# A state-space block and neighbourhood attention on eight cores: the first three tiles fed directly, two units projected together, and a convolution moved between the tiles

## The chip, the cores and the metric

The kernel runs on all 8 cores of one Trainium2 chip. Each core computes two of the sixteen images and nothing passes between cores. The metric is device time in microseconds of the slowest core. A core has five engines: TensorE (PE: matmuls), VectorE (DVE), ScalarE (ACT), GpSimd (POOL) and SyncE (SP, which issues most transfers). Each has its own instruction list and waits on semaphores. TensorE reads SBUF and writes PSUM; GpSimd touches SBUF only.

## The reference, cut to what matters

For each image `x` of 96 channels and 32 by 32 pixels, first a group normalisation and then a block of three directions (the image, mirrored left to right, mirrored top to bottom). Each direction is a branch:

```python
def branch(xi):
    h = conv3x3(xi, conv1_w) + conv1_b          # 96 -> 32 channels
    xn = layernorm(sequence_of(h))              # 1024 positions, 32 channels
    xm, z = split(xn @ in_proj_w.T)             # 64 channels each
    xc = silu(causal_conv_of_4_taps(xm))
    dt, Bm, Cm = split(xc @ x_proj_w.T)         # 2, 16, 16
    dt = softplus(dt @ dt_proj_w.T + dt_proj_b) # 64 channels
    # for every channel d and state s, along the 1024 positions:
    #   h[t] = exp(dt[t] * A[d, s]) * h[t-1] + dt[t] * xc[t] * Bm[t, s]
    #   y[t] = sum over s of h[t] * Cm[t, s]
    y = (y + xc * D_param) * silu(z)
    return y @ out_proj_w.T + skip_scale * xn
x = x + proj(layernorm(concat(branches)))
x = x + neighbourhood_attention(groupnorm(x))   # three window sizes, two heads each
```

## The kernel before

**Units and tiles.** One direction of one image is a unit; a core has six (U = 0 to 5, three per image). A unit's 64 channels by 16 states are cut into eight tiles of 8 channels by 16 states, so a tile fills 128 partitions by 1024 positions, and T = 8 U + t counts the 48 tiles of a core. Unit data are kept as 128 partitions by 512 columns: the two halves of the sequence lie one above the other.

**A tile.** TensorE spreads `dt` of 8 channels over 128 partitions into PSUM (`decay`, L971), ScalarE takes `exp(dt A)` in place (`tile` on ACT), TensorE spreads `dt x` (`input`, L958), VectorE multiplies it by B (L1450; the code's `tile` on DVE), VectorE scans along the positions (L1457), GpSimd multiplies the states by C in place (L1566), and TensorE sums the states of two tiles (`sum`, L988). The states lie in a ring `hs` of six tiles: tile T waits until the sum of tile T − 6 is done. At the end of a unit VectorE gates (L1468).

**Spreading from a stack.** TensorE spreads exact bf16 parts. `dt` and `dt x` (f = 0 and 1) are split into three bf16 parts: `hi` (ACT), `rest` (L724), `mid` (ACT), `lo` (L729). Four transfers (`stack`) put the parts of each quarter under one another, and one bf16 matmul with the 0/1 matrix `pick_dt` adds and spreads them. For unit 0 ScalarE issues these transfers (L1226), for the others SP (L807).

**A unit's preparation.** `in_x` and `in_z` project (unit 0 from `xseq` with four shifted 32-row matmuls per half, L919; the others from a copy `xn4` that holds the four shifts, L927), then silu, `dt` (L935), the softplus in activations and three VectorE statements (`sp_max` L1420, `sp_fix` L1425 and L1428), `dtx` (L1432), and `bc`, which for unit 0 spreads B and C directly (L939) and for the others goes out to memory (`bc_store`) and back broadcast (`bc_load`).

**Image preparation.** Statistics, group means by a matmul (`gmean`, `gvar`), normalisation into a padded image (`apply`), nine taps per half image (`conv`, L896, each tap a fp32 matmul that shows as two passes), a square and a variance matmul (`var`, L908), normalisation (`xhat`, L1405), and the three directions (`flip`). `join_weights` (L873 to L877 on TensorE, L1347 to L1361 on VectorE) prepares products of weights. The bias tables of the attention are summed on GpSimd (`biases`, L1545 to L1551) from transfers called `toeplitz`.

**The order.** `schedule()` writes one list of items per engine. `put` appends to the lists; `at(slot, ..., lag=1)` hangs items beside a tile's slot, TensorE in that slot and the other engines `lag` slots later; `finish(T)` appends what hangs at slot T, behind the tile's own items. An engine runs its list strictly in order. Up to the first tile the order is written by hand. In it image 1's convolution fills TensorE's pauses, unit 1's softplus also comes before tile 0, and the biases come as two blocks in slots 3 and 5. `BEFORE` and `bank_of` order the short matmul results that share PSUM banks; `USES` counts their readers.

Of the kernel before, what the change touches and what calls it, by code (L numbers as in the profile page):

```python
# [66 lines left out]
SKEWS = 2 + 2 * HEADS  # L67

# [62 lines left out]
READ_BY_ACT = {"gvar", "var", "in_x", "in_z", "dt", "bc", "center", "var2", "agvar", "qk", "value"}  # L131


def schedule():
# [27 lines left out]
    def values(I, size):  # L162
# [8 lines left out]
    put(conv(0, 1, 0, 4), ("var", 0, 0), ("xhat", 0, 0), conv(0, 1, 4, 9), ("flip", 0, 0, 0),  # L171
        conv(1, 0, 0, 1), ("var", 0, 1), ("xhat", 0, 1), ("flip", 0, 0, 1), ("silu_table",), ("join_weights",))
    put(*more(1, 3), ("in_x", 0), *more(3, 5), ("dt", 0), *more(5, 7), ("bc", 0, 0), ("bc", 0, 1), ("in_z", 0), *more(7, 8),
        ("bc", 0, 2), ("bc", 0, 3), *more(8, 12), ("in_x", 1), *more(12, 14), ("dt", 1), ("in_z", 1), *more(14, 2 * CONV_TAPS), on=("pe",))
    put(("in_x", 0), ("ln_table",), ("flip", 0, 1, None), ("dt", 0), ("xn4", 1), ("toeplitz",), ("sp_exp", 0), ("sp_log", 0), ("sp_max", 0),
        ("bc", 0, 0), ("bc", 0, 1), ("in_z", 0), on=OTHERS)
    put(("sp_fix", 0), ("dtx", 0), *both("hi", 0), ("bc", 0, 2), *both("rest", 0), *both("mid", 0), ("bc", 0, 3), *both("lo", 0), ("stack", 0),
        ("flip", 0, 2, None), ("xn4", 2), ("silu_table",), ("in_x", 1), ("ln_table",), ("residual", 0), ("residual", 1), on=OTHERS)
    put(("dt", 1), ("in_z", 1), on=("act",))
# [24 lines left out]
    at(3, ("biases", 0), lag=0)  # L204
    at(5, ("biases", 1), lag=0)

    for h in range(2):
        at(1 + 2 * h, ("var", 1, h))
        at(3 + 2 * h, ("xhat", 1, h), lag=0)
    for br in range(NBR):  # L210
        at(7 + br, ("flip", 1, br, None), lag=0)
# [1483 lines left out]
```

## Time and profile before

| | us |
|---|---|
| median of three timed runs (412.9 to 414.11) | 413.95 |
| the profiled execution | 411.73 |
| its span on the slowest core (core 5) | 409.9 |
| PE busy | 293.5 |
| VectorE busy | 305.7 |
| ScalarE busy | 215.0 |
| GpSimd busy | 191.0 |

The span runs from the first to the last instruction of the slowest core; the other seven cores spanned 404.9 to 409.8 us. Times in a timeline count from the start of the span. A matmul's record includes its drain, so neighbouring records overlap. A wait is put down to the last semaphore that came.

### The profile page before, as it was taken

Reading aid. Unit: us, or ns where it says so; the run is one execution under the profiler, and the core shown is the slowest. Engines: PE = TensorE matmul, PEld = TensorE weight load, DVE = VectorE, ACT = ScalarE, POOL = GpSimd, SP = SyncE. Lnnn points to the kernel's source line nnn. Section 1 sums busy time; section 2 is a strip of 40 time slices with the busy share of each in tenths; the row PEclk is TensorE's granted clock in tenths of the full one; section 3 lists DMA queues with packets and bytes.
Section 4 is the critical chain, followed back from the end, with each engine's and each line's share of the span. In section 5 each row is a group of like instructions: output and inputs, shape, how many; then the busy total and the mean of one; then the engine's idle time right before and its main releaser. Section 6 shows DMA issues by size and latency. Waiting matters only on the chain.

```text
span 409.9 us, 4726 instructions; the slowest of 8 cores (404.9 to 409.9 us)
## 1 busy us (share of the span) xinstructions
PE 293.5 (72%) x1482; PEld 117.1 (29%) x1482; DVE 305.7 (75%) x539; ACT 215.0 (52%) x451; POOL 191.0 (47%) x150
## 2 busy tenths in 40 slices
PE   1899985779484764874775787367793799958884
PEld 1433321221010110110111121011153557845562
DVE  3323150599999999999999989999844856737784
ACT  1115264664575583465374363252551878837691
POOL 1000000059864964874777377465730456424460
PEclk9999698865886996888689599665996588966999
DMA  7787716005133423420340034000296006920101
GB/s 179 152 54 76 182 57 128 1 13 131 49 51 54 116 73 64 104 78 8 75 110 1 11 82 100 2 1 0 52 180 115 0 22 141 157 33 2 38 4 38
DMA packets 17402, 28.02 MB, mean 68 GB/s; under 512 B 2878, under 2 KB 10256, under 8 KB 17378
## 3 DMA queue, kind: packets, MB, share of 16 engines
q1 hardware_dynamic: 16402, 26.54, 32.6%
q10 hardware_dynamic: 976, 1.18, 1.1%
q8 instruction: 12, 0.20, 0.2%
q14 instruction: 12, 0.10, 0.1%
HBM read 16.56 MB, written 5.93 MB: 55 GB/s over the span
## 4 chain that ended last, share of the span: by engine, by line
DVE 31%; PE 28%; issue 19%; DMA 11%; ACT 4%; ACTq 2%; SPq 2%; POOL 1%; DVEq 0%
DVE hs L1457 11%; PE psum L896 7%; DVE hs L1450 6%; DMA parts_scratch<-parts 6%; DVE arena L1425 3%; PE psum L1068 3%; PE psum L988 2%; PE psum L1091 2%; PE psum L971 2%; PE psum L1025 2%; PE psum L958 2%; PE psum L1050 2%; DMA qk_st<-parts_scratch 2%; ACTq L1226 2%; DVE stack L1503 1%
## 5 line engine op out<-in xcount | busy, mean ns | idle before, releaser
L1566 POOL TENSOR_TENSOR hs<-hs,arena 128x1024 f32<-128x1024 f32 x47 | 116.9, 2489 | 149.4 <-DVE hs L1457 149.1
L1457 DVE TENSOR_TENSOR_SCAN hs<-psum,hs 128x1024 f32<-128x1024 f32 x48 | 109.2, 2276 | 0.0
L1104 ACT ACTIVATE psum<-psum,a_col 128x1024 f32<-128x1024 f32 x48 | 52.1, 1086 | 79.4 <-PE psum L971 79.2
L1450 DVE TENSOR_TENSOR hs<-psum,arena 128x1024 f32<-128x1024 f32 x48 | 58.1, 1210 | 4.9 <-PE psum L958 4.9
L958 PE MATMUL psum<-stack,pick_dt 96*128 96x512 bf16 x96 | 36.6, 471 | 33.8 <-DVE hs L1450 33.6
L1593 POOL TENSOR_TENSOR stack<-stack,rden 128x384 f32<-128x384 f32 (+4 forms) x50 | 35.2, 707 | 51.1 <-DVE rden L1510 51.1
L971 PE MATMUL psum<-stack,pick_dt 96*128 96x512 bf16 x96 | 35.2, 454 | 28.4 <-DVE hs L1457 28.4
L1104 ACT ACTIVATE stack<-stack,mx 128x192 f32<-128x192 f32 (+4 forms) x100 | 41.2, 414 | 19.1 <-DVE mx L1503 19.0
L896 PE MATMUL psum<-early 96*96 96x512 f32 x72 | 40.2, 705 | 1.9 <-DVE early L1388 1.9
L1503 DVE CUSTOM_DVE_ANT_0 stack<-psum,bias 128x192 f32<-128x192 f32 (+4 forms) x100 | 27.2, 308 | 15.0 <-PE psum L1050 14.4
L988 PE MATMUL psum<-hs,consts 128*32 128x512 f32 x192 | 35.0, 792 | 1.9 <-DVE hs L1461 0.9
L1068 PE MATMUL psum<-consts,stack 128*96 128x128 f32 (+4 forms) x164 | 31.4, 315 | 2.1 <-POOL stack L1593 0.7
L958 PEld LDWEIGHTS psum<-stack,pick_dt 96*128 96x128 bf16 x96 | 7.0, 105 | 75.3 <-DVE hs L1450 48.2
L677 DVE COPY xz<-psum 96x512 f32<-96x512 f32 (+1 forms) x32 | 21.8, 680 | 7.0 <-PE psum L1068 6.9
L971 PEld LDWEIGHTS psum<-stack,pick_dt 96*128 96x128 bf16 x96 | 6.9, 104 | 66.6 <-DVE hs L1457 48.6
L1104 ACT ACTIVATE part<-arena 128x512 bf16<-128x512 f32 x24 | 14.4, 624 | 15.4 <-DVE arena L1432 9.5
L1068 PEld LDWEIGHTS psum<-consts,stack 128*96 128x96 f32 (+4 forms) x164 | 21.0, 153 | 4.2 <-POOL stack L1593 2.1
L1420 DVE SCALAR_TENSOR_TENSOR arena<-arena 128x512 f32<-128x512 f32 x6 | 4.0, 673 | 23.4 <-ACT arena L1104 23.4
L896 PEld LDWEIGHTS psum<-early 96*96 96x96 f32 x72 | 13.0, 193 | 25.5 <-issue 23.5
L1104 ACT ACTIVATION_READ_ACCUMULATOR stack<-stack,mx 128x1 f32 (+3 forms) x100 | 18.8, 188 | 0.0
L1034 PEld LDWEIGHTS psum<-wts,early 96*80 96x80 f32 (+4 forms) x164 | 16.7, 178 | 2.2 <-issue 1.5
L1034 PE MATMUL psum<-wts,early 96*80 96x32 f32 (+4 forms) x164 | 17.0, 257 | 0.0
(156 smaller groups left out, 480.3 us busy)
## 6 DMA issues: line engine op xcount, KB each, us to landing
arena<-bc_scratch SPq DMA_DIRECT2D x10, 512.0 KB
stack<-part SPq DMA_DIRECT2D x20, 192.0 KB, 3.2
xn<-xseq SPq DMA_DIRECT2D x5, 512.0 KB, 6.8
parts_scratch<-parts SPq DMA_DIRECT2D x12, 192.0 KB, 4.7
qk_st<-parts_scratch SPq DMA_DIRECT2D x12, 192.0 KB, 5.4
hs<-parts_scratch SPq DMA_DIRECT2D x12, 192.0 KB, 5.5
xin<-in_x SPq DMA_DIRECT2D x2, 384.0 KB, 8.2
stack<-part ACTq DMA_DIRECT2D x4, 192.0 KB, 5.1
```

The source lines that it names most:

```text
L896: i = nc.tensor.matmul(conv_ps[I][h][0:C, :], conv_w[:, tap, :], xpad[:, I, y0 + h * H // 2:y0 + (h + 1) * H // 2, x0:x0 + W], start=tap = ...
L958: i = nc.tensor.matmul(dx_ps[:, columns(h)], pick_dt[:, t // 2, :], stack[:, v, 1, 2 * h + t % 2, :], start=True, stop=True)
L971: i = nc.tensor.matmul(dt_ps[T % 2][:, columns(h)], pick_dt[:, t // 2, :], stack[:, U % 2, 0, 2 * h + t % 2, :], start=True, stop=True)
L988: i = nc.tensor.matmul(y_ps[o:o + CB, :], sum_states[:, m, :], hs[:, (U * TILES + 2 * m + g) % RING, columns(h)], start=m == 0, stop=m == ...
L1034: m = nc.tensor.matmul(front[0:nk, index * CB:(index + 1) * CB], positions(xg[:, br, :], br, i, c), v_w[:, br, :], start=True, stop=True)
L1068: m = nc.tensor.transpose(pt_ps[0:nk, bank(I, p), o:o + nq], sc[0:nq, ring(I, p), h, at:at + nk], ident[0:nq, 0:nq])
L1104: return nc.scalar.activation(out, in_, func, **k)
L1450: tt(hs[:, T % RING, :], dx_ps, bc[:, v, 0, :], ALU.mult).then_inc(u_done, 1)
L1457: nc.vector.tensor_tensor_scan(state, dt_ps[T % 2], state, 0.0, ALU.mult, ALU.add).then_inc(scan_done, 1)
L1503: nc.vector.tensor_tensor_reduce(sc[0:nq, r, h, 0:nk], s_ps[0:nq, bank(I, p), h * SEG:h * SEG + nk], bias(br, i, h), -1.0, 3e38, ALU.add, ...
L1566: tt(state, state, bc[:, v, 1, :], ALU.mult).then_inc(hc_done, 1)
L1593: tt(e, e, rden[0:nq, r, :].rearrange("p (h o) -> p h o", o=1).to_broadcast([nq, HEADS, nk]), ALU.mult).then_inc(norm_done, 1)
```

## The change

- **Warm.** TensorE begins with `WARM` = 6 fp32 matmuls on a zeroed piece of `ys`, ahead of its wait for the constants.
- **Direct tiles.** For T < `DIRECT` = 3, `decay` and `input` are fp32 matmuls (`spread`) of a 0/1 matrix `select` with the fp32 `dt` and `dt x` of unit 0. GpSimd builds `select` and `bc_w0` during the loads. Unit 0's `rest` (f = 0) and `lo` go to GpSimd, its stack transfers to SP, in slot 0. Unit 0's softplus buffers move into ring slots 4 and 5, so tile 4 waits until unit 0 is split.
- **Two units at once.** Unit 1 is projected from `xseq` too: `in_x01` runs the first halves of units 0 and 1, `in_x 0` the second halves, the two units' 32-row matmuls alternating. Their weights are loaded twice. `join_weights` comes ahead of the last five taps of image 0. Unit 1 uses no `xn4`. VectorE takes some copies from ScalarE.
- **Image 1's convolution** goes to the stretch before tile 0 (six taps) and to slots 0 to 4 (twelve taps), with its variances in slots 1 and 6, the first sum in slot 5, toeplitz in slot 4 and the residual in slots 6 and 8. Unit 1's softplus moves to slots 0 to 2.
- **Biases** are 18 single steps in slots 6 to 23.
- **`AFTER_DVE`.** GpSimd's multiply by C waits, at four tiles per unit, for VectorE's statement of that slot.

```diff
+DIRECT = 3
-    put(conv(0, 1, 0, 4), ("var", 0, 0), ("xhat", 0, 0), conv(0, 1, 4, 9), ("flip", 0, 0, 0),
-        conv(1, 0, 0, 1), ("var", 0, 1), ("xhat", 0, 1), ("flip", 0, 0, 1), ("silu_table",), ("join_weights",))
...
+    put(conv(0, 1, 0, 4), ("var", 0, 0), ("xhat", 0, 0), ("join_weights",), ("flip", 0, 1, 0), conv(0, 1, 4, 9), ("flip", 0, 0, 0),
+        ("var", 0, 1), ("xhat", 0, 1), ("flip", 0, 0, 1), ("flip", 0, 1, 1))
+    put(("in_x01", 0), conv(1, 0, 0, 1), ("in_x", 0), ("in_x", 1), ("in_z", 0), ("in_z", 1), conv(1, 0, 1, 3), ("dt", 0), ("dt", 1), ("bc", 0, 0),
+        ("bc", 0, 1), ("bc", 1), ("bc", 0, 2), ("bc", 0, 3), conv(1, 0, 3, 6), ("decay", 0, 0), ("input", 0, 0), on=("pe",))
+    put(("silu_table",), ("in_x", 0), ("in_x", 1), ("ln_table",), ("dt", 0), ("sp_exp", 0), ("sp_log", 0), ("dt", 1), ("bc", 1), ("hi", 0, 0), ("bc", 0, 2),
+        ("hi", 0, 1), on=("act",))
+    put(("in_z", 0), ("in_z", 1), ("flip", 0, 2, None), ("bc", 0, 0), ("bc", 0, 1), ("sp_max", 0), ("sp_fix", 0), ("dtx", 0), on=("dve",))
+    put(("xn4", 2), ("bc_store", 1), on=("sp",))
+    put(("select",), ("rest", 0, 0), ("lo", 0, 0), on=("pool",))
+    at(0, ("bc", 0, 3), ("mid", 0, 0), ("rest", 0, 1), ("mid", 0, 1), ("sp_exp", 1), ("sp_log", 1), ("lo", 0, 1), ("stack", 0), lag=0)
...
+    at(0, conv(1, 0, 6, 9))
+    at(1, ("var", 1, 0))
+    at(3, ("xhat", 1, 0), lag=0)
+    for n in range(3):
+        at(1 + n, conv(1, 1, 2 * n, 2 * n + 2))
+    at(4, conv(1, 1, 6, 9))
+    at(5, ("sum", 0, 0), lag=0)
+    at(6, ("var", 1, 1))
+    at(8, ("xhat", 1, 1), lag=0)
+    at(4, ("toeplitz",), lag=0)
+    at(6, ("residual", 0), lag=0)
+    at(8, ("residual", 1), lag=0)
+    for n in range(HEADS * BIAS_STEPS):
+        at(6 + n, ("biases", *divmod(n, BIAS_STEPS)), lag=0)
...
+def after_dve():
+
+    out = {}
+    for n in range(1, UNITS):
+        base = max(TILES * (n - 1), 0)
+        for lag, name in enumerate(("dt", "dtx", "rest", None, "lo")):
+            if name and base + lag >= 0:
+                out[base + lag] = name, n
+    return out
...
+            def spread(out, T, src):
...
+                for h in range(2):
+                    rows = slice(h * D, (h + 1) * D)
+                    i = nc.tensor.matmul(out[:, columns(h)], select[rows, T, :], src[rows, :], start=True, stop=True)
+                return i
...
+            pe.wait_ge(warm, 1)
+            for n in range(WARM):
+                nc.tensor.matmul(fronts[1][0:C, :], ys[:, 0:C], ys[:, 0:HALF], start=True, stop=True)
...
+                    for t in range(TAPS):
+                        m = [nc.tensor.matmul(fronts[1 + U][h * D:(h + 1) * D, :], in_x0[rows_of(U), t, :], xseq[rows_of(U), 0, h * HALF + t:(h + 1) * HALF + t],
+                                              start=t == 0, stop=t == TAPS - 1) for U in range(2)]
...
+                    if T in AFTER_DVE:
+                        part_name, n = AFTER_DVE[T]
+                        if part_name == "lo":
+                            pool.wait_ge(lo_done, 2 * (n + 1))
+                        else:
+                            pool.wait_ge({"dt": dt_done, "dtx": dtx_done, "rest": rest_done[0]}[part_name], n + 1)
```

## Rows read from the trace of the kernel before

**Rows 1.** The page's first line: the span of the profiled execution.

```profile
span 409.9 us, 4726 instructions; the slowest of 8 cores (404.9 to 409.9 us)
```

**Rows 2.** Windows by stage: start:end, length, each engine's busy us (count), granted clock, DMA.

```profile
41.54:80.18 38.64, 31.83 (x74) 9.67 (x74) 10.89 (x16) 20.80 (x30) 0.00 (x0) 0.82 0.41 95
80.18:107.97 27.79, 20.00 (x50) 4.67 (x50) 27.01 (x16) 14.92 (x22) 21.25 (x20) 0.69 0.30 71
107.97:293.60 185.63, 121.86 (x450) 25.66 (x450) 180.74 (x131) 94.90 (x119) 120.76 (x66) 0.80 0.23 52
```

**Rows 3.** VectorE's groups from 80 to 295 us, and L1425's own line.

```profile
L1457 DVE TENSOR_TENSOR_SCAN hs<-psum,hs 128x1024 f32<-128x1024 f32 x48 | 109.2, 2276 | 0.0
L1450 DVE TENSOR_TENSOR hs<-psum,arena 128x1024 f32<-128x1024 f32 x48 | 58.1, 1210 | 4.9 <-PE psum L958 4.9
L1425 DVE SCALAR_TENSOR_TENSOR arena<-arena 128x512 f32<-128x512 f32 x4 | 10.9, 2714 | 0.1
...
L1425 DVE SCALAR_TENSOR_TENSOR arena<-arena x6: 677/2712/2717, 53.1 to 223.0; 128x512 f32<-128x512 f32 x6
```

**Rows 4.** Timelines of VectorE and GpSimd around the two long statements.

```profile
100.65 7.40 DVE L1405 TENSOR_TENSOR early<-early,sq 96x512 f32<-96x512 f32 x1
...
101.23 4.64 POOL L1566 TENSOR_TENSOR hs<-hs,arena 128x1024 f32<-128x1024 f32 x2
...
122.28 2.64 POOL L1566 TENSOR_TENSOR hs<-hs,arena 128x1024 f32<-128x1024 f32 x1 [1.00 <-DVE hs L1457]
```

**Rows 5.** Timeline of TensorE's startup: start, length, pieces merged (x counts passes).

```profile
8.89 3.44 PE L863 MATMUL psum<-consts,hs 32*96 32x32 f32 x18
...
14.63 6.90 PE L896 MATMUL psum<-early 96*96 96x512 f32 x8 [1.90 <-DVE early L1388]
...
21.91 1.94 PE L896 MATMUL psum<-early 96*96 96x512 f32 x4
...
30.72 5.31 PE L896 MATMUL psum<-early 96*96 96x512 f32 x12
...
37.04 0.71 PE L873 MATMUL psum<-dt_pair 2*128 2x128 f32 x4
...
38.26 1.88 PE L896 MATMUL psum<-early 96*96 96x512 f32 x4
41.54 3.65 PE L919 MATMUL psum<-xseq,rest 32*64 32x512 f32 x16 [1.39 <-DVE proj_w L1361]
...
52.94 1.13 PE L939 MATMUL psum<-xz,qk_st 64*128 64x512 f32 x4
...
69.45 2.05 PE L935 MATMUL psum<-xz,dt_w 128*128 128x512 f32 x2 [4.55 <-ACT xz L1104]
```

**Rows 6.** Windows of the first projection and of what follows it.

```profile
41.54:45.19 3.65, 3.65 (x17) 1.27 (x17) 0.73 (x1) 0.00 (x0) 0.00 (x0) 0.99 0.86 163
45.19:51.92 6.73, 6.73 (x8) 2.42 (x9) 0.00 (x0) 3.30 (x5) 0.00 (x0) 0.50 0.72 199
```

**Rows 7.** Timeline from unit 0's dt·x to tile 0.

```profile
54.66 0.69 DVE L1432 TENSOR_TENSOR arena<-arena,xz 128x512 f32<-128x512 f32 x1
...
60.90 6.39 ACTq L1226 DMA_DIRECT2D stack<-part  x4
...
80.18 1.21 DVE L1450 TENSOR_TENSOR hs<-psum,arena 128x1024 f32<-128x1024 f32 x1
```

**Rows 8.** Prices of single steps: page group, page transfers, and three timeline pieces.

```profile
L1104 ACT ACTIVATE psum<-psum,a_col 128x1024 f32<-128x1024 f32 x48 | 52.1, 1086 | 79.4 <-PE psum L971 79.2
...
stack<-part SPq DMA_DIRECT2D x20, 192.0 KB, 3.2
...
76.03 0.67 ACT L1104 ACTIVATE sq<-psum,conv_bias 96x512 f32<-96x512 f32 x1
76.73 0.75 DVE L1400 TENSOR_SCALAR early<-psum,conv_bias 96x512 f32<-96x512 f32 x1 [1.06 <-ACT sq L1104]
...
119.41 1.07 PE L988 MATMUL psum<-hs,consts 128*32 128x512 f32 x8
```

More of the change, by code:

```diff
@@ L67 @@
 SKEWS = 2 + 2 * HEADS
+BIAS_STEPS = 3 + 2 + 4
+WARM = 6
 HALF_DONE = 4, PV_GROUPS
@@ L175, in schedule @@
[L175 to L179, printed above, removed]
@@ L183, in schedule @@
     for n in range(1, UNITS):
         first = TILES * (n - 2)
-        base = -1 if n == 1 else first + TILES
+        base = max(first + TILES, 0)
         if n > 1:
-            at(first + 3, ("in_z", n))
+            at(first + 3 + (n == 3), ("in_z", n))
             at(first + 6, ("silu_table",), *(("silu_z", U) for U in (range(3) if n == 2 else (n,))), lag=0)
@@ L202, in schedule @@
         at(first + TILES + 3 if n > 1 else 1, ("bc_load", n), lag=0)
[L204 to L209, printed above, removed]
+    at(0, conv(1, 0, 6, 9))
[12 more added lines that the diff above has]
+        at(6 + n, ("biases", *divmod(n, BIAS_STEPS)), lag=0)
     for br in range(NBR):
-        at(7 + br, ("flip", 1, br, None), lag=0)
+        at(9 + br, ("flip", 1, br, None), lag=0)
     def slot(U, t):
@@ L231, in schedule @@
     at(slot(5, 7), ("qk", 0, 1, 0))
-    put(("input", 0, 0))
     finish(-1)
@@ L237, in schedule @@
         U, t = divmod(T, TILES)
-        put(("decay", U, t))
-        if t % 2 and T >= SUM_LAG:
+        if T:
+            put(("decay", U, t))
+        if t % 2 and T > SUM_LAG:
             put(("sum", *divmod((T - SUM_LAG) // 2, TAPS)))
@@ L359 @@
 BEFORE = {}
-for n in range(5):
+for n in range(6):
     chain = [item for item in USES if bank_of(item) == n]
@@ L690, in by_pool @@
                 return item[1] == 0 and item[3] < 2
-            return item[1] > 0 and item[0::2] in (("lo", 0), ("rest", 1))
+            if item[1] == 0:
+                return item != ("rest", 0, 1)
+            return item[0::2] in (("lo", 0), ("rest", 1))
         def order2(eng, ops, I, third):
@@ L797, in _ @@
                         sp.dma_start(dst, t[:, at:at + 11 * n * size].rearrange("h (q m) -> q h m", m=size)[:, :, 0:ROW2]).then_inc(toep_loaded, 16)
-                elif name == "stack" and item[1]:
+                elif name == "stack":
                     U = item[1]
@@ L855, in _ @@
                 front = fronts[bank_of(item)]
-                if (name in READ_BY_ACT or name in READ_BY_DVE) and name != "value":
+                if reader(item) and name != "value" and item[0:2] not in (("in_x", 0), ("in_x", 1)):
                     front_free(pe, item)
@@ L1169, in _ @@
                     A(xc[:, U % 3, :], front, ACT.Silu, bias=w["cvd_b"]).then_inc(act_read, 1)
-                elif name == "in_z":
+                elif name == "in_z" and item[1] > 1:
                     U = item[1]
@@ L1221, in _ @@
                     A(dt_ps[T % 2], dt_ps[T % 2], ACT.Exp, scale=a_col[:, col:col + 1]).then_inc(da_done, 1)
-                elif name == "stack" and item[1] == 0:
-                    act.wait_ge(lo_done, 2)
-                    for q in (0, 2, 1, 3):
-                        act.dma_start(stack[:, 0, :, q, :], parts_all[q * CB:(q + 1) * CB, :, :, :]).then_inc(stack_loaded[0][q % 2], 16)
                 elif name == "center":
@@ L1349, in join_weights @@
                 tt(in_x0, in_x0, taps0, ALU.mult)
-                for h in range(2):
-                    rows = slice(h * D, (h + 1) * D)
-                    src = w["bc"][rows, h * 2 * S:(h + 1) * 2 * S].rearrange("p (n o s) -> p n o s", n=2, o=1)
-                    nc.vector.tensor_copy(bc_w0[rows, :, :, :], src.to_broadcast([D, 2, D8, S]))
                 nc.vector.tensor_scalar(q_b[:, 0:1], w["qkv_b"][:, 0:1], HD ** -0.5, None, ALU.mult)
```

200 lines of the change are left out of this document (134 added, 66 removed).

## The prediction, made before the changed kernel was run

> **What bounds the kernel now.** I read the page first: the profiled span is 409.9 us [rows 1], and 1.8 us lie outside it (the execution took 411.73 us; the three timed runs have a median of 413.95 us, 2.2 us above). Then one call of windows cut at the events that matter [rows 2]. From the first tile's input product at 107.97 (tile 6) to the last scan at 293.60, VectorE is busy 180.74 of 185.63 us: it is the bound. From 80.18 (tile 0) to 107.97 it is busy 27.01 of 27.79, so it looks like the bound too. Before that, from 41.54 to 80.18, it works 10.89 of 38.64 us: VectorE is waiting for its first tile. The tail behind 293.60 is attention, and the diff leaves it alone. So there are three places to price: how early tile 0 can start, how long tiles 0 to 5 take, and VectorE's stalls after tile 6.
>
> Then I looked for the stalls. A tile costs VectorE one scan (2.28 us) and one input product (1.21 us, its end overlapping), a pitch of 3.3 us [rows 3]. One statement stands out there: L1425, the correction of the softplus, has a minimum of 677 ns and a median of 2712 ns, and four of its calls lie among the tiles [rows 3]. The timeline of GpSimd shows why: its multiply by C began at 122.28 and ran 2.64 us, just when L1425 of unit 2 wanted to run [rows 4]. Worse, L1405 at 100.65 lasted 7.40 us, while GpSimd went through bias sums, two multiplies (101.23, 4.64 us) and more bias sums without a pause [rows 4]. Both statements read two SBUF operands, as the multiply does.
>
> The last view is TensorE's startup, instruction by instruction, with the granted clock [rows 5, 6].
>
> **Part 1, the array kept busy during the loads.** Today the first four taps of the convolution are eight passes in 6.90 us, 0.86 each; the next four passes take 1.94 us, 0.48 each with the drain [rows 5]. Six matmuls on zeros (twelve passes) now start once VectorE has zeroed their operand, at about 1.3 us (an estimate). At the slow length they end near 11.6; if the clock rises behind 6.9 us of work, as in that row, near 9.9; the small matmuls of 8.89 queue behind them. Those 18 would shrink from 3.44 us to about 1.9. Then TensorE idles for some 2 us until the image is normalised, and a clock that rose may fall again before the first tap. Bounds: 1.5 us lost (late end, first taps slow anyway) to 4.4 us gained (1.0 from the start, 3.4 from eight passes at half length). The rows are nearer to the losing end, since small matmuls and a pause lie between; I take 1 us gained.
>
> **Part 2, the order up to tile 0.** I move TensorE's list through its new order with today's lengths. Today's tap after the first variance starts at 30.72 [rows 5].
> - join_weights comes first: 1.2 us (37.04 to the next tap at 38.26) gives 31.9. Five taps at 0.86 give 36.2. The square (0.7 us, [rows 8]) and the variance (1.0, two passes) give 38.1.
> - Units 0 and 1 together: 16 matmuls of 32 rows. Today's 8 matmuls (16 passes in two column halves) took 3.65 us [rows 5], so two ran side by side. The new pairs differ in rows, not in columns; the four passes of L939, which differ in rows, took 1.13 us [rows 5], so these run side by side too. Twice 3.5 us, and one tap between: 46. The flips of the second half, four steps of 0.7 to 0.8 behind the variance, are ready at 41, under the first half. If the pairs did not overlap, 7 us more.
> - Both in_z (four passes like L939's each): 2.0, two taps 1.7, two dt 2.0 (half of L935's slow 2.05 each), five bc products 3.2, three taps 2.6: 57.3. The softplus of unit 0 (activations and VectorE steps of 0.7) ends at about 56 beside them, and GpSimd has built the selection matrices long before.
> - The fp32 decay and input products of tile 0 have L939's shape: 1.13 each. Tile 0's input product on VectorE would start at 59.4.
>
> Today it starts at 80.18 although unit 0's dt·x was finished at 55.3 [rows 7]: between lie the splitting, four transfers issued by ScalarE (6.39 us of its queue at 60.90, [rows 7]), a silu table behind them, and unit 1's softplus. All this leaves the path: tiles 0 to 2 read fp32 products directly and the stack is issued by SP. The gain with a fast clock is 20.8 us.
>
> The clock takes some back. In the 32-row projection of today the granted clock was 0.99, and from its end 0.50, the 1.2 GHz level, for 6.7 us of full work [rows 6]. The new 32-row stretch is three times as long (two halves and both in_z). Bounds: 0 (no fall) and 17 us (everything from 42.4 to 59.4 at half speed). One fall like today's costs 3.4 us; I take 4. **Tile 0 starts 20.8 + 1 − 4 = 17.8 us earlier, at 62.4.**
>
> **Part 3, tiles 0 to 5.** Image 1's convolution now lies between the tiles. In slot 0 TensorE does, after tile 0's product (1.2), the next input product (1.13), a bc product again (0.9), three taps (2.6), then tile 1's decay (1.13); the exponential takes 1.09 and the square 0.7 before VectorE can copy the convolution (0.75), multiply (1.1) and scan (2.2) [rows 3, 5, 8]. That is 13.0 us to the end of scan 1, where VectorE alone would need some 11. Slots 2 to 5 run at VectorE's pace: three more tiles (9.9), dtx, rest, xhat and lo (2.5), the second copy (0.75), and then tile 6 waits for the sum of tiles 0 and 1 (1.07 us, [rows 8]), which is now placed behind the last tap; about 1 us of waits between. I get 28.2 us with a fast clock against 27.79 today; the 7.40 us of L1405 that disappears here pays for what comes in. The stack is wanted first by tile 3; its transfers are issued 7 us after tile 0 and take 3.2 us to land [rows 8], at 12.5, and TensorE is at 13.5: hidden, by 1 us. Tile 4 waits for the last split, done at 7: hidden by 11. Slow clock throughout adds about 12 us; today's stretch had 0.69 granted [rows 2]. With full work I expect it to be mostly fast: 30.7, **2.9 us lost**.
>
> **Part 4, GpSimd's waits.** The multiply of four of a unit's tiles now waits for VectorE's step beside it. L1425 then meets no multiply: 4 × (2.71 − 0.68) = 8.1 us gained. GpSimd starts that multiply 2 us later. Queued behind it are the next multiplies, the sums, and, six tiles later, VectorE's ring; eight multiplies of 2.4 us are 19 of the 35 us that a unit takes (185.63 us for 42 tiles, [rows 2]), so GpSimd catches up. xhat of image 1's second half comes after tile 6 now: 0.6 lost. The last step (lo) may still meet a late multiply: bounds 0 to 2.4 us for each of four units; I take 0.3 each, 1.2. **Gain 6.3 us.**
>
> In the Trainium skill, "SBUF — State Buffer", section "Who interferes with whom", a VectorE instruction with two SBUF inputs and a GpSimd instruction that reads SBUF exclude each other for the whole instruction, and the one that comes second waits. L1425 agrees (one multiply of 2.64 us, [rows 4]); at L1405 the wait covered several GpSimd instructions (7.40 us, [rows 4]), and there the measurement decides.
>
> Part 5, the rest: bias sums one per slot, tables, toeplitz, residual and two extra small loads per weight lie beside VectorE's tiles or, for SP, in a queue that is next wanted at 49 us: I cost them at nothing. Without that cover the biases cost what L1405 shows, 6.7 us.
>
> **The sum.** −17.8 + 2.9 − 6.3 = −21.2 us: 411.7 becomes 390.5, and in medians 413.95 becomes 392.7. I say 392.
>
> **The rivals.**
> 1. *The clock stays high.* TensorE works almost without a pause from the projection on, which speaks for it; today's fall in the same kind of matmul speaks against. Then −20.8, −1 to −4.4, +0.4, −6.3: 382 to 386.
> 2. *TensorE becomes the bound of tiles 0 to 5 (or of the startup) at the low level.* Slots 0 to 4 hold 12 of 18 taps. 36 to 39 us for them instead of 30.7: 398 to 401. Against: full work has raised the clock within 7 us each time [rows 5, 6].
> 3. *GpSimd takes the lock back.* It runs late after each wait, has a bias sum behind every multiply in tiles 6 to 23, and xhat or lo meets both: as at 100.65, 6.7 us once or 2.4 us in each of four units (instead of 0.3), 399 to 401. By the rule of the Trainium skill named above only the one instruction in its way would count: 2.4 us once, 395.
> 4. *Not faster.* One mechanism: the clock falls in the projection and stays at 0.50 until tile 6. 17 instead of 4, and 12 instead of 2.5: 22.5 us more, 415. It decides when the low stretch lasts some 45 us on end; the longest in the startup today is 7.
> 5. *The busy array does nothing for the first taps.* That is the losing end of part 1: 395, inside the forecast.
>
> **How the numbers follow.** Forecast (387 to 397) 0.56, rival 1 0.16, rival 2 0.15, rival 3 0.08, rival 4 0.05. The range leaves out the best of rival 1 and rival 4: 383 to 403. About 0.3% is what a measurement here can tell from no change. Faster 0.94, same 0.02, slower 0.04.
>
> **What the changed profile would show.** The first tap's passes at 0.43 or at 0.86 (part 1). Sixteen passes of the projection per half in 3.5 us, and the granted clock behind it (part 2). Tile 0's product at 62, tile 6's 31 us later with VectorE idle some 4 us in between (part 3). L1425 at 0.68 and no L1405 above 1 us; GpSimd's multiplies beginning after L1428, L1432, L724, L729 (part 4). The prediction is wrong if tile 0 comes after 68, if tiles 0 to 5 take over 36 us, or if VectorE loses more after tile 6 than today.

## The result and the profile after

Six timed runs of the changed kernel have a median of 388.25 us (387.58 to 394.23), those of the kernel before on the same chip 414.3; an earlier set of four gave 388.31 against 413.83. The ratio of the times is 0.9392 [0.9351, 0.9433] in the first set and 0.9392 [0.9350, 0.9435] in the second. The forecast was 392, so the change gave 25.2 us by the ratio where 22 were expected. The rows below are of the second set, whose profiled execution took 388.0 us; the one of the first set was a slow one, 393.39 us.

The page's first line, against [rows 1]:

```profile
span 386.2 us, 4824 instructions; the slowest of 8 cores (380.4 to 386.2 us)
```

Windows of the changed kernel by the same events as [rows 2]: from unit 0's first projection to tile 0's input product, tiles 0 to 5, tile 6 to the last scan, and the tail. Columns: length, then busy time of TensorE, its weight loads, VectorE, ScalarE and GpSimd, granted clock, DMA share, GB/s.

```profile
37.56:58.62 21.06, 20.94 (x77) 6.61 (x76) 7.37 (x11) 13.08 (x19) 1.15 (x1) 1.00 0.44 57
58.62:86.81 28.19, 23.11 (x75) 7.55 (x76) 25.42 (x22) 13.90 (x21) 16.10 (x9) 1.00 0.42 110
86.81:269.77 182.96, 127.29 (x450) 28.10 (x448) 173.78 (x131) 102.25 (x127) 122.53 (x79) 0.79 0.24 56
269.77:386.20 116.43, 86.16 (x833) 60.23 (x830) 72.94 (x332) 73.61 (x265) 47.41 (x59) 0.86 0.37 69
```

These cuts give the whole account. The projection starts at 37.56 instead of 41.54 (−3.98), the stretch from there to tile 0 takes 21.06 instead of 38.64 (−17.58), tiles 0 to 5 take 28.19 instead of 27.79 (+0.40), the stretch behind them 182.96 instead of 185.63 (−2.67), and the tail 116.43 instead of 116.30 (+0.13). The sum is −23.7, the difference of the spans 409.9 and 386.2. In the third stretch VectorE's busy time fell by 6.96 us, from 180.74 to 173.78, but its idle time rose from 4.89 to 9.18: more than half of that gain was lost in a new place.

The slowest core is not a typical one. Over the eight cores of the two executions the stretch behind tile 6 took 183.21 to 185.89 us before (median 185.65) and takes 180.42 to 182.96 now (median 181.1): 4.5 us less on a middle core, 2.7 on the slowest. Tiles 0 to 5 took 27.79 to 30.97 before, least on the slowest core, and take 28.18 or 28.19 on every core now. From the projection to tile 0 are 38.3 to 39.7 before and 21.06 or 21.07 now.

TensorE up to tile 0, against [rows 5]. L904 are the warm matmuls, L917 the 18 small ones, L955 the taps, L978 the 32-row projection, L898 the direct products.

```profile
1.46 7.51 PE L904 MATMUL psum<-ys 96*96 96x512 f32 x12 [1.46 <-DVE ys L1384]
...
9.21 3.42 PE L917 MATMUL psum<-consts,hs 32*96 32x32 f32 x18
...
14.93 5.87 PE L955 MATMUL psum<-early 96*96 96x512 f32 x8 [1.89 <-DVE early L1470]
...
37.56 3.65 PE L978 MATMUL psum<-xseq,rest 32*64 32x512 f32 x16
...
56.52 1.99 PE L898 MATMUL psum<-hs,qk_st 64*128 64x512 f32 x8
```

The statement that stood out before, L1425, is L1515 now. Its own line (durations in ns: minimum, median, maximum) shows no long call left, against [rows 3]:

```profile
L1515 DVE SCALAR_TENSOR_TENSOR arena<-arena x5: 691/692/694, 66.0 to 200.2; 128x512 f32<-128x512 f32 x5
```

And the new stall, in the timeline of tiles 6 to 8. L1052 is `decay`, L966 the variance of image 1's second half, L1032 the input product on TensorE, L1545 that on VectorE; L1204 and L1206 load ScalarE's tables.

```profile
88.36 1.28 ACT L1204 ACT_TABLE_LOAD   x1
89.65 1.67 ACT L1186 ACTIVATE xz<-xz 128x512 f32<-128x512 f32 x3
91.23 0.67 ACT L1186 ACTIVATE xz<-psum,wts 128x512 f32<-128x512 f32 x1
91.91 1.28 ACT L1206 ACT_TABLE_LOAD   x1
91.95 2.02 PE L966 MATMUL psum<-sq,consts 96*96 96x512 f32 x2 [3.26 <-ACT xz L1186]
...
97.75 1.23 DVE L1545 TENSOR_TENSOR hs<-psum,arena 128x1024 f32<-128x1024 f32 x1 [4.21 <-PE psum L1032]
```

The variance is in slot 6 by the new order. Its PSUM bank still holds unit 2's `in_x`, which ScalarE reads only behind the table load and three silus of slot 6. TensorE, strictly in order, waits 3.26 us, its clock falls (granted 0.50 from 91.95 to 94.00; 2.02 us for two passes that took 1.10 at the fast level), and a `decay`, a sum and tile 8's input product queue behind it. VectorE idles 4.21 us up to 97.75, and on all eight cores tile 8 comes 10.94 or 10.95 us after tile 6, where two tiles took 7.12 to 7.43 before.

### The profile page after: what moved, and what is told of

The parts are those of the page before. It is cut to its first block, busy times and chain, and to the rows that moved or that the text cites. A ratio compares the mean times of both kernels' runs of the same rounds, so it can differ in the third digit from the quotient of the medians.

```text
span 391.6 us, 4824 instructions; the slowest of 8 cores (379.4 to 391.6 us)
## 1 busy us (share of the span) xinstructions
PE 300.8 (77%) x1520; PEld 121.8 (31%) x1520; DVE 294.1 (75%) x540; ACT 210.2 (54%) x445; POOL 190.9 (49%) x161
## 4 chain that ended last, share of the span: by engine, by line
PE 38%; DVE 27%; issue 17%; DMA 10%; ACT 4%; SPq 2%; POOL 1%; DVEq 0%; ACTq 0%
DVE hs L1552 10%; PE psum L955 7%; DMA parts_scratch<-parts 6%; DVE hs L1545 6%; PE psum L1150 3%; PE psum L1070 3%; PE psum L1173 3%; PE psum L1032 2%; PE psum L904 2%; PE psum L1107 2%; PE psum L1052 2%; PE psum L1132 2%; PE psum L978 2%; SPq L883 2%; DMA qk_st<-parts_scratch 2%
## 5 line engine op out<-in xcount | busy, mean ns | idle before, releaser
L1685 POOL TENSOR_TENSOR hs<-hs,arena 128x1024 f32<-128x1024 f32 x47 | 111.4, 2370 | 68.9 <-DVE hs L1552 36.6
L1545 DVE TENSOR_TENSOR hs<-psum,arena 128x1024 f32<-128x1024 f32 x48 | 58.1, 1211 | 14.6 <-PE psum L1032 9.6
L1052 PE MATMUL psum<-stack,pick_dt 96*128 96x512 bf16 x90 | 33.6, 462 | 21.7 <-DVE hs L1552 21.7
L1032 PE MATMUL psum<-stack,pick_dt 96*128 96x512 bf16 x90 | 33.4, 459 | 20.9 <-DVE hs L1545 18.8
L1598 DVE CUSTOM_DVE_ANT_0 stack<-psum,bias 128x192 f32<-128x192 f32 (+4 forms) x100 | 27.2, 308 | 17.1 <-PE psum L1132 16.8
L955 PE MATMUL psum<-early 96*96 96x512 f32 x72 | 36.4, 645 | 2.0 <-DVE early L1470 2.0
L1070 PE MATMUL psum<-hs,consts 128*32 128x512 f32 x192 | 35.8, 809 | 2.5 <-DVE early L1482 2.0
L712 DVE COPY xz<-psum 96x512 f32<-96x512 f32 (+1 forms) x32 | 21.8, 681 | 6.1 <-PE psum L1150 6.1
L1032 PEld LDWEIGHTS psum<-stack,pick_dt 96*128 96x128 bf16 x90 | 6.5, 103 | 60.5 <-DVE hs L1545 36.8
L1052 PEld LDWEIGHTS psum<-stack,pick_dt 96*128 96x128 bf16 x90 | 7.0, 108 | 58.1 <-DVE hs L1552 38.7
L763 POOL TENSOR_TENSOR hs<-hs,part 128x512 f32<-128x512 f32 x1 | 1.2, 1153 | 46.5 <-ACT part L1186 46.5
L1186 ACT ACTIVATE part<-arena 128x512 bf16<-128x512 f32 x20 | 12.2, 624 | 12.1 <-DVE arena L1523 9.1
L955 PEld LDWEIGHTS psum<-early 96*96 96x96 f32 x72 | 11.9, 175 | 21.5 <-issue 19.1
```

What stands on the lines that cost most here:

```text
L955: i = nc.tensor.matmul(conv_ps[I][h][0:C, :], conv_w[:, tap, :], xpad[:, I, y0 + h * H // 2:y0 + (h + 1) * H // 2, x0:x0 + W], start=tap = ...
L1032: i = nc.tensor.matmul(dx_ps[:, columns(h)], pick_dt[:, t // 2, :], stack[:, v, 1, 2 * h + t % 2, :], start=True, stop=True)
L1052: i = nc.tensor.matmul(dt_ps[T % 2][:, columns(h)], pick_dt[:, t // 2, :], stack[:, U % 2, 0, 2 * h + t % 2, :], start=True, stop=True)
L1070: i = nc.tensor.matmul(y_ps[o:o + CB, :], sum_states[:, m, :], hs[:, (U * TILES + 2 * m + g) % RING, columns(h)], start=m == 0, stop=m == ...
L1186: return nc.scalar.activation(out, in_, func, **k)
L1545: tt(hs[:, T % RING, :], dx_ps, bc[:, v, 0, :], ALU.mult).then_inc(u_done, 1)
```

## The experiments

All twelve were measured in five rounds against the kernel before, in three groups of four that share its runs. So kernels are compared by their ratio to the kernel before; a difference of two ratios times 414 us is what one edit is worth. The changed kernel itself is the first.

**Unaltered.** 

> The changed kernel once more, unaltered. Expected 386 to 390 us (ratio 0.935 to 0.943). Theory: the profile shows tile 0 at about 60.5, tile 6 about 28 us later with the granted clock at 1.00 in between, and after tile 6 a pause of VectorE of about 4 us in front of tile 8's input product. Rival: the pause and the short gain after tile 6 (1.9 us from tile 6 to the last scan, against 6.3 forecast) belong to that one execution; then this profile shows the full 6 us there.

0.9392 [0.9350, 0.9435], the same as in the first set.

**Without the warm matmuls.**

```diff
-WARM = 6
+WARM = 0
```

> The six matmuls on zeros at the start are left out. Theory: they only push the group mean from 8.5 to 10.2 and the clock has fallen again before the first tap, so without them the first tap starts 1.4 us earlier, its eight passes take 6.7 to 6.9 us as with them, and the time falls by 1 to 1.5 us. Rival: they are what keeps the clock up later in the startup; then the projection or tiles 0 to 5 show a granted clock under 1.00 and the time rises by 3 us or more.

388.48 us, 0.9399 [0.9357, 0.9441]: no difference that these intervals of some 1.7 us to either side can show. TensorE of this kernel:

```profile
9.26 3.44 PE L917 MATMUL psum<-consts,hs 32*96 32x32 f32 x18
...
15.00 5.59 PE L955 MATMUL psum<-early 96*96 96x512 f32 x8 [1.89 <-DVE early L1470]
```

With them the small matmuls start at 9.21 and take 3.42, and the first eight passes start at 14.93 and take 5.87. The warm-up buys neither. The eight passes differ more from core to core than between the kernels: 5.45 to 7.04 us without the warm matmuls, 5.87 to 6.56 with them, 5.44 to 6.94 in the kernel before. In the changed kernel the granted clock is at the 1.2 GHz level in the pause already, ahead of the first tap:

```profile
13.00:15.00 2.00, 0.11 (x2) 0.10 (x1) 1.96 (x10) 1.25 (x4) 0.00 (x0) 0.50 0.91 173
```

The window of the kernel without warm matmuls over its first taps: three passes in 2 us, at a granted clock of 1.00.

```profile
15.00:17.00 2.00, 2.00 (x3) 0.86 (x4) 1.25 (x3) 0.35 (x3) 0.00 (x0) 1.00 0.84 178
```

**Filling the rest of the pause.** Three more matmuls on zeros between the small matmuls and the first tap.

```diff
                     nc.tensor.matmul(front[0:C, 0:1], mean_grp, sm(I, 5), start=True, stop=True).then_inc(front_full, 1)
+                    if I == 0:
+                        for n in (HALF, HALF, HALF // 2):
+                            nc.tensor.matmul(y_ps[0:C, 0:n], ys[:, 0:C], ys[:, 0:n], start=True, stop=True)
```

> Three matmuls on zeros (six passes, 2.2 us at the fast length) are added between the last small matmul of image 0 (13.0) and the first tap (14.9). Theory: the pause between them is what lets the clock go; with it filled, the first eight passes take 3.5 us instead of 5.9, everything up to tile 0 moves 2.1 us earlier (2.4 less 0.3 by which the first tap is late), and the kernel ends near 386.2, 1.5 to 2.5 us below the changed kernel. Rival: the small matmuls before already let the clock go; the filler itself then runs at the slow length and holds the first tap back, so the time is 0 to 2.4 us above the changed kernel, 388.3 to 390.7.

391.26 us, 0.9438 [0.9394, 0.9482]: not faster, as the rival had it, and by the intervals not surely slower. Timeline and windows of this kernel (granted clock, DMA share and GB/s are a window's last three columns; L942 is the filler, L958 the taps):

```profile
13.84 3.20 PE L942 MATMUL psum<-ys 96*96 96x512 f32 x6
16.84 4.50 PE L958 MATMUL psum<-early 96*96 96x512 f32 x8
```

```profile
13.00:15.00 2.00, 2.00 (x10) 1.35 (x10) 1.24 (x7) 0.46 (x2) 0.00 (x0) 1.00 0.85 142
15.00:17.00 2.00, 2.00 (x5) 0.96 (x4) 1.96 (x6) 1.07 (x3) 0.00 (x0) 0.56 0.89 206
```

Between 13 and 17 us TensorE is busy without a gap, and the granted clock falls all the same, behind 15 us. The first tap comes 1.9 us later than in the changed kernel (1.1 of it already at the small matmuls, as the warm-up took 8.83 us in this execution), the eight passes shrink by 1.4, and they end 0.5 later (21.34 against 20.80). So the pause is not needed for the clock to fall. The filler is not without effect, though. On four of the eight cores of this execution the eight passes take 3.60 us, on the others 4.18 to 4.88. On these others tiles 0 to 5 then take 29.88 to 30.86 us instead of 28.18, with the granted clock at 0.50 from 69.90 to 73.20 on the profiled core; the changed kernel has no such fall there. Why it comes is open, and the slowest core decides the time.

**Units 0 and 1 one after the other in the projection.**

```diff
-                    for t in range(TAPS):
-                        m = [nc.tensor.matmul(fronts[1 + U][h * D:(h + 1) * D, :], in_x0[rows_of(U), t, :], xseq[rows_of(U), 0, h * HALF + t:(h + 1) * HALF + t],
-                                              start=t == 0, stop=t == TAPS - 1) for U in range(2)]
+                    m = [None, None]
+                    for U in range(2):
+                        for t in range(TAPS):
+                            m[U] = nc.tensor.matmul(...)
```

> The 32-row matmuls of units 0 and 1 no longer alternate: in each half all four shifts of unit 0 come first, then those of unit 1. Theory: only matmuls next to each other on different rows run side by side, so each half takes about 7 us instead of 3.65 (16 passes at 0.43), tile 0 comes 6 to 7 us later (its input product near 65), and the kernel ends near 395; the granted clock stays at 1.00 as long as TensorE does not pause. First rival: the order does not matter, the halves stay at 3.65, and the time within 1 us of the changed kernel. Second rival: the lone 32-row matmuls lower the clock as the ones before the change seemed to; then the taps and products behind them take 0.86 and more a pass, and the loss is 10 us or more, 398 and above.

403.9 us, 0.9744 [0.9709, 0.9780]: 14.6 us slower than alternating. The loss of overlap is there, and the second rival's clock with it. Timeline and windows of this kernel (L980 is the projection, L955 a tap):

```profile
39.44 7.58 PE L980 MATMUL psum<-xseq,rest 32*64 32x512 f32 x16
46.94 2.02 PE L955 MATMUL psum<-early 96*96 96x512 f32 x2
```

```profile
45.00:52.00 7.00, 7.00 (x9) 1.58 (x8) 0.00 (x0) 0.00 (x0) 0.00 (x0) 0.50 0.18 48
52.00:60.00 8.00, 8.00 (x20) 2.28 (x19) 0.45 (x1) 1.20 (x2) 0.00 (x0) 0.50 0.00 0
60.00:66.30 6.30, 6.30 (x8) 1.97 (x7) 1.74 (x3) 1.46 (x2) 0.00 (x0) 0.50 0.36 39
```

On this core the first half takes 7.58 us instead of 3.65, the clock falls to the 1.2 GHz level within it and stays there until 66, and tile 0 comes at 75.74. Timeline and window of another core (core 3), where the clock holds through the first half, tell the two losses apart:

```profile
37.71 5.42 PE L980 MATMUL psum<-xseq,rest 32*64 32x512 f32 x16
```

```profile
37.71:43.13 5.42, 5.42 (x18) 1.75 (x17) 1.22 (x2) 3.41 (x4) 0.00 (x0) 1.00 0.57 54
```

The order alone costs 1.8 us in this half, and 5.42 stands on five of the eight cores; the theory's doubling is not there. The larger part is the clock, which falls on every core, between 39 and 51 us, for a longer or a shorter time. From the projection to tile 0 are 36.3 us on the slowest core instead of 21.06, 15.2 more (26.3 to 38.0 over the eight cores); the rest of the 17.1 by which tile 0 is late on it lay ahead of the projection in this execution. So the order of the 32-row matmuls decides two things: how far they run side by side, and whether this stretch keeps the fast clock. In the Trainium skill, "TensorE: Matmul & The Clock Gate", section "Why this matters for your kernels", matmuls of few rows run at the same time when each is on a row group of its own; the alternating half with its 3.65 us agrees, and the 5.42 at the same clock show what the order in the list is worth.

**No direct tiles.** Tile 0 waits for the split and the stack, as all others do.

```diff
-DIRECT = 3
+DIRECT = 0
...
-        ... ("bc", 0, 3), conv(1, 0, 3, 6), ("decay", 0, 0), ("input", 0, 0), on=("pe",))
+        ... ("bc", 0, 3), conv(1, 0, 3, 6), on=("pe",))
...
-    at(0, ("bc", 0, 3), ("mid", 0, 0), ("rest", 0, 1), ("mid", 0, 1), ("sp_exp", 1), ("sp_log", 1), ("lo", 0, 1), ("stack", 0), lag=0)
+    put(("bc", 0, 3), ("mid", 0, 0), ("rest", 0, 1), ("mid", 0, 1), ("lo", 0, 1), ("stack", 0), on=OTHERS)
+    put(("input", 0, 0), ("decay", 0, 0), on=("pe",))
+    at(0, ("sp_exp", 1), ("sp_log", 1), lag=0)
```

> The changed kernel with no tile fed directly: tiles 0 to 2 come from the bf16 stack like all others, so unit 0's split and its four transfers (issued by SP) lie before tile 0. Theory: tile 0 moves from 58.6 to about 65 (split 3 us, transfers 5 to 6), and the slots after it shorten by 2 to 3 us because the decay and input products are half as long: 3 to 6 us slower than the changed kernel, 391 to 394 us. Rival: the direct feed is worth nothing, as TensorE has convolution to do meanwhile: within 1 us of 388.

398.14 us, 0.9644 [0.9602, 0.9686]: 10.4 us slower than the changed kernel, more than the theory or the rival. Timeline, then windows:

```profile
63.75 1.01 PE L1034 MATMUL psum<-stack,pick_dt 96*128 96x512 bf16 x2 [7.18 <-DMA stack<-part]
...
64.87 1.22 DVE L1546 TENSOR_TENSOR hs<-psum,arena 128x1024 f32<-128x1024 f32 x1 [7.54 <-PE psum L1034]
```

```profile
56.57:63.75 7.18, 0.00 (x0) 0.03 (x1) 0.74 (x1) 1.51 (x3) 2.47 (x3) 0.77 0.36 97
63.75:67.00 3.25, 2.71 (x7) 0.84 (x8) 1.22 (x1) 1.35 (x2) 0.00 (x0) 0.50 0.41 94
...
64.87:96.11 31.24, 26.50 (x67) 8.32 (x66) 23.96 (x20) 13.22 (x18) 14.28 (x7) 0.77 0.32 79
```

Tile 0 comes 6.25 us later, close to the top of the theory. What it left out is the consequence: TensorE has nothing to do for 7.18 us, its clock falls to the lower level, and tiles 0 to 5, full of taps, take 31.24 instead of 28.19, 3.05 more, at a granted clock of 0.77 instead of 1.00.

**Two direct tiles instead of three.**

```diff
-DIRECT = 3
+DIRECT = 2
```

> Tile 2 is fed from the stack and no longer directly; tiles 0 and 1 stay direct. In the changed kernel the input product of tile 2 is made on TensorE at about 65.6, the stack's transfers are issued at 65.4 and land some 3.8 us later, near 69.2. Theory: the product of tile 2 waits until then, the variance, two taps and the decay of tile 2 queued behind it follow 1.8 us later than now (decay at 72.9 instead of 71.07), scan 2 with them; 1 to 3.5 us slower, near 390. Rival: VectorE has enough other work in those slots (softplus of unit 1, a copy), so the delay is absorbed and the time is within 0.7 us of the changed kernel.

392.13 us, 0.9476 [0.9437, 0.9514]: 3.5 us slower, the upper end of the theory. TensorE of this kernel:

```profile
66.42 1.13 PE L898 MATMUL psum<-hs,qk_st 64*128 64x512 f32 x4
71.06 1.01 PE L1032 MATMUL psum<-stack,pick_dt 96*128 96x512 bf16 x2 [3.52 <-DMA stack<-part]
71.87 1.91 PE L966 MATMUL psum<-sq,consts 96*96 96x512 f32 x2
73.57 3.41 PE L955 MATMUL psum<-early 96*96 96x512 f32 x4
```

The product of tile 2 waits 3.52 us for the stack, and the two passes of the variance and four of the taps run at the slow length behind it (1.91 and 3.41 instead of 1.07 and 1.88). From tile 0 to tile 6 are 31.54 us (60.47 to 92.01) instead of 28.19. Three direct tiles are enough, two are not.

**All of image 1's convolution ahead of tile 0.**

```diff
-        ... conv(1, 0, 3, 6), ("decay", 0, 0), ("input", 0, 0), on=("pe",))
+        ... conv(1, 0, 3, 9), conv(1, 1, 0, 9), ("decay", 0, 0), ("input", 0, 0), on=("pe",))
...
-    at(0, conv(1, 0, 6, 9))
-    for n in range(3):
-        at(1 + n, conv(1, 1, 2 * n, 2 * n + 2))
-    at(4, conv(1, 1, 6, 9))
```

> The changed kernel with the last twelve taps of image 1's convolution ahead of tile 0 instead of in slots 0 to 4. Theory: tile 0 is 10.3 us later (12 taps of 0.86), tiles 0 to 5 go at VectorE's pace and take 24.5 to 26 us instead of 28.2: 7 to 8.5 us slower than the changed kernel, 395 to 397 us. Rival: in the slots the taps cost nearly what they cost ahead of them, since tile 1's decay waits for three of them: less than 3 us slower.

396.61 us, 0.9604 [0.9568, 0.9641]: 8.8 us slower. Timeline and window:

```profile
53.66 13.12 PE L952 MATMUL psum<-early 96*96 96x512 f32 x30
66.70 1.99 PE L895 MATMUL psum<-hs,qk_st 64*128 64x512 f32 x8
```

```profile
68.81:96.22 27.41, 17.98 (x51) 3.97 (x52) 24.01 (x19) 12.57 (x19) 16.08 (x9) 0.78 0.43 113
```

The 24 passes more, at 0.43, move tile 0 by 10.2 us (68.81), and without them tiles 0 to 5 take only 0.8 less (1.5 to 1.7 on six of the eight cores). The taps between the tiles are almost free. The granted clock is 0.78 here where it is 1.00 with the taps; how much of their price that hides was not measured.

**No waits of GpSimd for VectorE.**

```diff
-AFTER_DVE = after_dve()
+AFTER_DVE = {}
```

> GpSimd's multiply by C no longer waits for VectorE's statement of the slot; all else as in the changed kernel. Theory of the prediction: the second softplus statement then meets the multiply again in each of units 1 to 5, 2.7 us instead of 0.7, and the time rises by 8 to 10 us. Rival: the holds give as much back as they take (late sums, late splits); then the second statement is slow again but the time rises by less than 3 us.

405.13 us, 0.9812 [0.9768, 0.9856]: 17.4 us slower, about twice what the theory said and far from the rival. The own lines of L1515 and L769 (`lo`), and one row of VectorE's timeline (L1487 is `xhat`):

```profile
L1515 DVE SCALAR_TENSOR_TENSOR arena<-arena x5: 2711/2711/2720, 66.0 to 215.2; 128x512 f32<-128x512 f32 x5
```

```profile
L769 DVE TENSOR_TENSOR part<-arena,part x5: 664/666/3194, 89.7 to 236.2; 128x512 bf16<-128x512 f32 x5
```

```profile
80.32 2.83 DVE L1487 TENSOR_TENSOR early<-early,sq 96x512 f32<-96x512 f32 x1
```

The theory counted L1515 alone. Five calls lose 2.02 each (10.1), since unit 1's softplus lies among the tiles too, `xhat` loses 2.15 and one `lo` 2.5. VectorE's busy time from tile 6 to the last scan is 184.11 us instead of 173.78. Tiles 0 to 5 take 34.88 instead of 28.19, 6.7 more, of which 4.2 are these two statements; VectorE's idle time there is 4.86 instead of 2.77.

**The same waits alone, in the kernel before** (units 2 to 5; `AFTER_DVE` and the waits of L1566's place as in the change, for `n > 1`).

```diff
+            if name and n > 1:
+                out[base + lag] = name, n
```

> The kernel before with one part of the change alone: GpSimd's multiply by C waits for VectorE's statement of the slot, for units 2 to 5. Theory: L1425 falls from 2.7 to 0.7 us in four calls and nothing is given back: 7 to 8.5 us less, 406 to 407 us. Rival: GpSimd, made late, gives half of it back in late sums or late splits: 409 to 411.

404.71 us, 0.9791 [0.9743, 0.9839]: 8.6 us faster than before. From tile 6 to the last scan it takes 175.88 us, 9.75 less than before and 7 less than the changed kernel. The own line of its L1439, which is L1425 before, and VectorE's timeline ahead of tile 6 (L1419 is `xhat`):

```profile
L1439 DVE SCALAR_TENSOR_TENSOR arena<-arena x6: 676/692/693, 53.4 to 219.1; 128x512 f32<-128x512 f32 x6
```

```profile
100.51 9.90 DVE L1419 TENSOR_TENSOR early<-early,sq 96x512 f32<-96x512 f32 x1
110.34 1.21 DVE L1464 TENSOR_TENSOR hs<-psum,arena 128x1024 f32<-128x1024 f32 x1
```

All of L1425's long calls are gone. The bias block is not: on this core `xhat` takes 9.90 us. In the kernel before it takes 7.40 to 7.50 us on four cores and 9.80 to 9.90 on the other four, so the waits made it no longer. Here it begins while GpSimd is in a run of bias sums, and gets through only behind two multiplies and nine more bias sums, of 101.18 to 109.9. In the Trainium skill, "SBUF — State Buffer", section "Who interferes with whom", the instruction that comes second waits for the whole of the one in its way; here, as in [rows 4], it waited for a whole run of them, and the measurement decides.

**The bias steps alone, in the kernel before.**

```diff
-    at(3, ("biases", 0), lag=0)
-    at(5, ("biases", 1), lag=0)
+    for n in range(HEADS * BIAS_STEPS):
+        at(6 + n, ("biases", *divmod(n, BIAS_STEPS)), lag=0)
```

> The kernel before with another part alone: the 18 bias sums one per slot from slot 6 on instead of in two blocks in slots 3 and 5. Theory: the normalisation of image 1's second half (L1405, 7.40 us) then meets at most one multiply: 4 to 6.7 us less, 407 to 410 us. Rival: TensorE and ScalarE are as late there as VectorE, and the wait only changes its name: within 1.5 us of before.

409.04 us, 0.9906 [0.9870, 0.9941]: 3.9 us faster. VectorE's timeline:

```profile
100.42 0.66 DVE L1406 TENSOR_TENSOR early<-early,sq 96x512 f32<-96x512 f32 x1
...
135.66 3.19 DVE L730 TENSOR_TENSOR part<-arena,part 128x512 bf16<-128x512 f32 x1
```

The 7.40 us of [rows 4] are 0.66, and tile 6 comes 6.5 us earlier (101.48). Then 2.5 us go at once in unit 2's `lo`, which now meets a bias sum and a late multiply behind it. In the changed kernel, which has the waits too, no `lo` on VectorE takes over 0.93 us. The two parts alone, without the rest of the change, were not run together.

**The new stall removed.** Unit 2's silu group moves from slot 6 to slot 5, so its bank is read before the variance wants it.

```diff
+            if n > 2:
-            at(first + 6, ("silu_table",), *(("silu_z", U) for U in (range(3) if n == 2 else (n,))), lag=0)
+                at(first + 6, ("silu_table",), ("silu_z", n), lag=0)
...
+    at(5, ("silu_table",), *(("silu_z", U) for U in range(3)), ("in_x", 2), ("ln_table",), lag=0)
```

> ScalarE's silu table, three silus of z and the silu of unit 2's projection are done one slot earlier, behind the squaring of image 1's second half; TensorE's list is unaltered. Theory: TensorE stands at image 1's second variance for the PSUM bank that unit 2's projection holds until ScalarE reads it, and tile 7's decay and tile 8's input product are queued behind; with the read 4 us earlier the pause of 4.2 us in front of tile 8 goes, and the time falls by 3 to 4.5 us. Rival: that pause is caused by the low clock or by the ring; then it stays and the time stays within 1 us.

385.35 us, 0.9303 [0.9265, 0.9341]: 3.7 us faster than the changed kernel. Its TensorE and VectorE at the same place (L968 is the variance, with no wait; L1547 is tile 8's input product):

```profile
90.03 1.02 PE L968 MATMUL psum<-sq,consts 96*96 96x512 f32 x2
```

```profile
94.96 1.20 DVE L1547 TENSOR_TENSOR hs<-psum,arena 128x1024 f32<-128x1024 f32 x1
```

From tile 6 to tile 8 are 6.65 us instead of 10.94, on every core, and from tile 6 to the last scan 177.43 instead of 182.96 (medians of the eight cores: 176.8 and 181.1).

**The silu edit and the filler together.** The two diffs above.

> Both improvements together: the filler between the small matmuls and the first tap, and unit 2's silu taken one slot earlier so that the second variance of image 1 finds its bank free. Theory: they act in different stages and add up: 3.7 from the silu, measured, and 1.5 to 2.5 from the filler, 382 to 383.5. Rival: the filler does nothing or costs its own length, and the time is that of the silu edit alone, 385.4, or up to 2 us above it.

385.03 us, 0.9299 [0.9275, 0.9323]: the silu edit alone, to the last tenth of a per cent. The filler adds nothing to the time, and the two versions with the silu edit are the fastest measured.

## Why the prediction came out, point by point

The time fell inside the range and 4 us below the value, on a sum of −23.7 in the spans against −21.2. Its terms were off by more than that, in both directions: the start gave 3.8 more than the sum has, tiles 0 to 5 2.5 more, the stretch behind them 3.6 less. That these nearly cancel is luck.

**What bounds the kernel** held: the three places of the prediction are where the change acts, and the tail did not move.

**Part 1** was mis-sized: 1 us gained was taken, and the runs without and with the warm matmuls are the same. The sentence that the 18 small matmuls would shrink to 1.9 us is wrong: 3.42 us at a granted clock of 1.00, behind warm passes that had reached the fast length. That the clock would fall again before the first tap was right (0.50 from 13 to 15 us); that the pause is needed for it is not, as the filler showed. This is the mechanism of rival 5, without the 1.5 us that it lost: the first eight passes take 5.87 instead of 6.90, but 5.59 with no warm-up at all, and from core to core they differ by more, so the difference is not the warm-up's.

**Part 2**, the fast order, held: the projection starts at 37.56, each half takes 3.65 us, and the pairs run side by side, which the run without the alternation shows (7.58, and 5.42 where the clock held). The term that failed is the clock fall of 4 us. It did not occur: granted 1.00 from 37.56 to 86.81. Its other bound, 17 us, was no fancy either: with the units one after the other the stretch took 15.2 us more, most of it by the clock: the core with the shortest low stretch lost 5.2. The 7 us set down for pairs that do not overlap were too much: 1.8 for the first half at the fast clock. The row read for it [rows 6] was one unit's projection in two column halves; the new one alternates two row groups. That this is the difference that counts was not tested; the runs show that the clock falls when the alternation goes. With no fall the prediction gives −20.8, and −21.8 with the 1 us of part 1; −21.6 was measured on the slowest core, and −20.5 between the medians of the eight cores. So rival 1 is what happened up to tile 6, without its gain from part 1.

**Part 3** held in its fast-clock form: 28.2 forecast, 28.19 measured, closer than its working deserves. The stack is first wanted by tile 3 on TensorE 13.5 us after tile 0 (72.13, no wait), and VectorE waits 1.34 us at tile 6 for the sum. The 2.5 us added for a slow clock are the mis-sized part. That the stack is hidden by little was right: one direct tile less costs 3.5 us. What the prediction did not see is how much rests on TensorE not pausing here: a wait of 3.5 or 7.2 us brings the clock down, and tiles 0 to 5 then take another 3 (with two direct tiles the wait itself lies in them). The 27.79 that it started from was the shortest of the eight cores, where `xhat` took 7.40 and not 9.90.

**Part 4** had the mechanism right and the sum wrong. The waits are worth 8.6 us alone in the kernel before, near the forecast's 8.1 for L1425, and nothing was given back behind tile 6 there (175.88 us instead of 185.63). In the new order VectorE's busy time fell by 7.0, and `lo` costs 0.82 at the median instead of 0.66, so the 1.2 us set aside for it was more than enough. But 2.7 remained of the 6.3 (4.5 on a middle core), and the step that failed is the one that gave image 1's second variance no price: placed in slot 6, it waits on a PSUM bank that ScalarE frees late, 4.2 us at tile 8. That wait follows from the order of banks, and the prediction followed only VectorE's statements. Moving the silus by one slot gave back 3.7; on a middle core the stretch is then 8.9 us shorter than before, more than the 6.3.

**Part 5** held: beside the tiles no statement of VectorE shows the biases beyond the 0.16 of `lo`. Rival 3, GpSimd taking the lock back, is what the bias steps do without the waits (2.5 us), and with them it did not happen. Rivals 2 and 4, the low clock, did not come in this order; one reordering of the 32-row matmuls brings a low stretch of some 20 us, and a pause of TensorE a shorter one.

The direct experiments also say what the start is made of. Of the 21.6 us by which tile 0 came earlier, 6.3 are the direct tiles' alone and 10.2 would be lost had the last twelve taps stayed ahead of it.

## What to carry to other kernels

When work is moved between tiles, follow the buffers it uses as well as its engine: here a variance lost, by the bank that it shared with a silu, 4.2 of the 7.0 us that VectorE's shorter statements had brought. Here a feed that lets TensorE go on without a pause is worth more than the pause itself, since the clock falls with it and the matmuls that follow pay again. Where small matmuls use part of the array, try them alternating between the parts.

## What the runs showed that was not expected

- Matmuls of 32 rows, alternating between two row groups, kept the granted clock at 1.00 and took 3.65 us for 16 passes; the same matmuls, one group after the other, took 5.42 at that clock, and then the clock fell, on the slowest core to 0.50 for some 20 us (7.58 with the fall inside).
- The 18 small matmuls of 32 columns took 3.42 to 3.44 us with and without warm matmuls ahead of them, and the clock fell behind 15 us even where a filler left no pause. What lets it fall there stays open.
- A granted clock of 1.00 in a window of the first microseconds does not say that the first taps run at it: without the warm matmuls the window 15.00:17.00 shows 1.00, and the eight passes take 5.59 us (0.70 each) where later ones take 0.44 (12 in 5.31 us, [rows 5]). The trace of that core has no record of the clock ahead of 18.9 us, so the 1.00 is no measurement there.
- VectorE's `xhat` took 9.90 us beside a run of GpSimd instructions, and 0.66 in the run with single bias steps; the two multiplies in that run of instructions take 4.64 together, and no single instruction there takes longer than such a multiply.
